# Image and text tokens through two window-attention blocks, a time mix and 16 experts: attention reordered, MLP gain folded, experts taken in pairs

**Profile.** How to read it: one execution, slowest core, us unless ns; L and a number is a source line. 1 busy time by engine, 2 the same in 40 slices (tenths; PEclk the granted TensorE clock), 3 DMA queues, 4 the chain that set the end, 5 groups by cost and what they waited for, 6 DMA issues and landing times. The chain is left out here.

```text
span 7250.4 us, 179381 instructions
## 1 busy us (share of the span) xinstructions
PE 6187.3 (85%) x63491; PEld 3811.4 (53%) x63491; DVE 4766.1 (66%) x9521; ACT 3330.0 (46%) x6232; POOL 3049.3 (42%) x3036
## 2 busy tenths in 40 slices
PE   7799999998879888889887666669999999999998
PEld 2366666665446666666544222235555555555555
DVE  2476666676446666666645799966666666666666
ACT  4444444445764444444477566633333333333333
POOL 6433333331003333333300687755555555555555
PEclk7799999999989999999999888879999999999999
DMA  3100000000000000000000000000000000000000
GB/s 38 24 1 1 1 1 1 1 1 2 0 9 1 2 1 1 1 1 1 2 0 0 2 1 1 1 11 8 8 8 6 8 8 8 8 6 8 8 8 9
DMA packets 19752, 37.73 MB, mean 5 GB/s; under 512 B 6114, under 2 KB 11074, under 8 KB 18976
## 3 DMA queue, kind: packets, MB, share of 16 engines
q0 software_dynamic: 6336, 5.69, 1.1%
q1 hardware_dynamic: 12768, 22.48, 1.0%
HBM read 14.99 MB, written 13.16 MB: 4 GB/s over the span
## 5 line engine op out<-in xcount | busy, mean ns | idle before, releaser
L1695 POOL TENSOR_TENSOR moe_acc<-moe_acc,moe_scaled 128x512 f32<-128x512 f32 x816 | 1041.5, 1276 | 1111.9 <-DVE moe_scaled L1628 1080.1
L504 POOL TENSOR_TENSOR scores<-scores,rmax 128x392 f32<-128x392 f32 x768 | 648.9, 845 | 1905.4 <-DVE rmax L771 1905.4
L663 ACT ACTIVATE pt<-pt_ps 98x512 f32<-98x512 f32 x1024 | 613.0, 599 | 1485.0 <-PE pt_ps L581 1479.7
L1518 ACT ACTIVATE moe_hidden<-moe_phid,moe_b 128x512 f32<-128x512 f32 x816 | 561.5, 688 | 1349.6 <-PE moe_phid L1418 1341.0
L1429 PEld LDWEIGHTS moe_pout<-moe_w,moe_hidden 128*64 128x64 f32 x26112 | 847.9, 140 | 527.7 <-issue 292.2
L1418 PE MATMUL moe_phid<-moe_h,moe_w 64*128 64x512 f32 x3264 | 954.8, 662 | 98.6 <-issue 97.8
L1429 PE MATMUL moe_pout<-moe_w,moe_hidden 128*64 128x64 f32 x26112 | 967.3, 228 | 28.1 <-DVE moe_hidden L1622 23.6
L1628 DVE TENSOR_TENSOR moe_scaled<-moe_pout,moe_wt 128x512 f32<-128x512 f32 x816 | 557.0, 683 | 432.7 <-PE moe_pout L1429 432.7
L1622 DVE TENSOR_SCALAR moe_hidden<-moe_phid,moe_b 128x512 f32<-128x512 f32 x816 | 605.6, 742 | 351.0 <-PE moe_phid L1418 350.0
L766 DVE TENSOR_TENSOR scores<-pscore,score_bias 128x392 f32<-128x392 f32 x1024 | 577.1, 564 | 295.2 <-PE pscore L566 282.6
L566 PE MATMUL pscore<-kx,qbd 64*128 64x196 f32 x4096 | 627.2, 383 | 50.7 <-issue 37.3
(11 more groups left out here) (220 smaller groups left out, 10385.7 us busy)
## 6 DMA issues: line engine op xcount, KB each, us to landing
fused_out<-moe_result SPq DMA_DIRECT2D x102, 126.0 KB
txt_rows<-in_tables,txt_ids POOLq DMA_INDIRECT x198, 3.3
patches<-in_patches SPq DMA_DIRECT2D x16, 196.0 KB, 3.3
score_bias<-in_amask SPq DMA_DIRECT2D x2, 784.0 KB
moe_w<-in_w SPq DMA_DIRECT2D x1, 1024.0 KB, 4.8
attn_w<-in_attn_w SPq DMA_DIRECT2D x2, 320.0 KB
moe_w<-in_w SPq DMA_DIRECT2D x1, 512.0 KB, 5.2
scores<-in_relbias SPq DMA_DIRECT2D x2, 196.0 KB
```

The costliest lines, as they stand in the source:

```text
L504: nc.gpsimd.tensor_tensor(scores[:, w % 4, :, :], scores[:, w % 4, :, :], rmax[:, w % 4, :].unsqueeze(2).broadcast_to([P, NH, WIN]), ALU.s ...
L663: nc.scalar.activation(pt[:, v % 2, :, :].rearrange("p g q -> p (g q)"), pt_ps[0:2 * WIN, :], ACT.Exp).then_inc(pt_out, 1)
L1518: nc.scalar.activation(hidden[:, e % 2, 0, :], phid[:, i % 3, 0:N], ACT.Relu, bias=b1[:, e:e + 1]).then_inc(hidden_act, 1)
L1695: nc.gpsimd.tensor_tensor(acc[:, buf, :, :], acc[:, buf, :, :], scaled[:, e % 2, :, :], ALU.add).then_inc(acc_out, 1)
```

**Old kernel.**

- median of three runs: 7245.1 us
- profiled execution, its own time: 7252.19 us
- its span: 7250.4 us
- PE, DVE, ACT, POOL busy: 85%, 66%, 46%, 42%
- mean granted TensorE clock: 0.93
- stretch 340 to 1745 us (attention, block 0): PE, DVE, ACT busy: 1276.58, 963.94, 656.77 us
- stretch 1745 to 2130 us (MLP, block 0): PE, DVE, ACT busy: 302.57, 189.02, 279.88 us
- stretch 2130 to 3650 us (attention, block 1): PE, DVE, ACT busy: 1345.97, 1000.25, 694.69 us
- stretch 5200 to 7250 us (most of the experts): PE, DVE, ACT busy: 1878.43, 1353.88, 672.14 us

**Reference program.**

```python
# twice, on 16 images of 56 x 56 tokens with 64 channels; windows of 7 x 7, 8 heads
h = layernorm(x, n1g, n1b)
q, k, v = split(windows(h) @ qkv_w.T + qkv_b)
x = x + unwindow(softmax(q * s @ k.T + rpb + mask) @ v @ proj_w.T + proj_b)
y = layernorm(x, n2g, n2b)
x = x + gelu(y @ w1.T + b1) @ w2.T + b2
...
# on all 16 x 3213 tokens: every expert is computed, the best two of 16 are weighed
x = layernorm(h)
w = softmax(top2(x @ gate_w + gate_b))
moe = sum_e w[e] * (relu(x @ w1[e] + b1[e]) @ w2[e] + b2[e])
h = h + layernorm(x + moe) * gamma + beta
```

**Change tried.** In attention, the query and key projections of the next strip come after the transposes and value products of slot 4, the second half of the values goes from slot 2 to slot 3, and the output's second transpose and its projection come one slot later. In the MLP the norm's gain goes into the up weights and its shift into the bias, once per block; the up product becomes a plain float32 product of 64 rows per image, and two image pairs make one turn of 16 strips. In the experts stage TensorE goes up, up, down, down; the up results have four banks, for which the banks of the centred chunk and of the transposed tokens become one; the accumulator's first sum is one accumulation group; the gate product is made in column halves; and the loop takes four chunks.

```diff
 # attention, TensorE: ahead() loses its w == 4 part, which becomes project(n)
-                    if w == 2:
+                    if w == 3:
                         pe.wait_ge(ofm_act, at(n - 1, 2, 1))
                         pe.wait_ge(ofm_dve, at(n - 1, 2, 1))
                         values(n, 1, pf)
...
+                if last is False and w == 4:
+                    project(n + 1)
-                if not first and w in (0, HALF):
+                if not first and w in (0, HALF + 1):
...
-                if w == 6 and not first:
+                if w == W - 1 and not first:
 # MLP, TensorE
-                        nc.tensor.matmul(pup[:, i, 0:N], upparts[:, 0, cols], parts[:, s, b, :],
-                                         start=True, stop=False)
-                        nc.tensor.matmul(pup[:, i, 0:N], upparts[:, 1, cols], parts[:, s, b, :],
-                                         start=False, stop=True).then_inc(up_mm, 1)
+                        rows = slice(C * b, C * b + C)
+                        nc.tensor.matmul(pup[:, 2 * half + b, 0:N], upg[rows, P * half:P * half + P], hn[rows, s, :],
+                                         start=True, stop=True).then_inc(up_mm, 1)
 # MLP, ScalarE: the Identity activation with gain and shift goes
-                        nc.scalar.activation(hn[:, c % 2, :], normed[:, c % 2, :], ACT.Identity,
-                                             bias=kit.col(f"n2b{layer}"), scale=kit.col(f"n2g{layer}")).then_inc(hn_out, 1)
 # MLP, VectorE: the split goes
-                            nc.vector.tensor_copy(parts[half, c, b, :], hn[half, c % 2, :]).then_inc(hi_out, 1)
...
-                            nc.vector.tensor_tensor(parts[other, c, b, :], hn[half, c % 2, :],
-                                                    parts[half, c, b, :].bitcast(F32), ALU.subtract).then_inc(lo_out, 1)
+            nc.vector.tensor_scalar(upg[:, :], up[:, :], kit.col(f"n2g{layer}"), None, ALU.mult).then_inc(upg_out, 1)
...
+                    nc.vector.tensor_tensor(hn[:, c, :], pcen[:, c % 4, 0:N], rstd[:, c % 2, :], ALU.mult).then_inc(hn_out, 1)
 # experts
-        pcen, pvar, pturn, phid, pout = ps("pcen", 512), ps("pvar", 512), ps("pturn", 512), ps("phid", 3, 512), ps("pout", 2, 512)
+        pcen, pvar, phid, pout = ps("pcen", 512), ps("pvar", 512), ps("phid", 2, 2, 512), ps("pout", 2, 512)
+        pturn = pcen
...
-                    nc.tensor.matmul(dst, h[:, buf, b], kit.ident[:, :], start=True, stop=False)
-                    done = nc.tensor.matmul(dst, wtt[:, b], w2b[:, :], start=False, stop=True)
+                    nc.tensor.matmul(dst[k], h[:, buf, b], kit.ident[:, :], start=(k == 0), stop=False)
+                for k, b in enumerate(blocks):
+                    done = nc.tensor.matmul(dst[k], wtt[:, b], w2b[:, :], start=False, stop=(k == NBLK - 1))
...
-                for e in range(E + 1):
+                for e in range(0, E + 2, 2):
                     if e < E:
                         up(j, buf, e)
+                        up(j, buf, e + 1)
                         if left:
                             ahead(e, j + 1, 1 - buf)
+                            ahead(e + 1, j + 1, 1 - buf)
                     if e > 0:
+                        down(j, e - 2)
                         down(j, e - 1)
```

More of the change, by code:

```diff
@@ L555, in ahead, with project @@
                     values(n, 0, pb)
+            def project(n):
+                pe.wait_ge(hn_out, at(n, 1, 1))
+                nc.tensor.matmul(pb[:, 0:N], weights[:, 1, :], hn[:, :, 0, :], start=True, stop=True).then_inc(k_mm, 1)
+                nc.tensor.matmul(pa[:, 0:N], weights[:, 0, :], hn[:, :, 0, :], start=True, stop=True).then_inc(q_mm, 1)
             def slot(n, buf, w, where, first, last):
@@ L619, in _ @@
             for w in range(W):
+                if w == 5:
+                    project(0)
                 ahead(0, w)
@@ L666, in slot @@
                     ahead(n + 1, 1 - buf, w)
-                if not first and w in (1, HALF + 1):
+                if not first and w in (1, HALF + 2):
                     g = w // HALF
@@ L674, in slot @@
                     done.then_inc(ofm_act, 1)
-                if not first and w == 6:
+                if not first and w == W - 1:
                     act.wait_ge(proj_mm, at(n - 1, 1, 1))
@@ L777, in slot @@
                                                 ALU.subtract).then_inc(shifted_dve, 1)
-                if last is not None and w in (0, 3):
-                    values(n, buf, w // 3)
+                if last is not None and w in (0, 4):
+                    values(n, buf, w // 4)
                 if last is False:
@@ L792, in mlp @@
     N, K = STRIP, STRIPS
+    S = 2 * K
     with ExitStack() as ctx:
@@ L797, in mlp, with strip @@
         sems = lambda names: [sem(n) for n in names.split()]
-        up = sb("up", [P, 4 * C])
+        up, upg = sb("up", [P, 4 * C]), sb("upg", [P, 4 * C])
         down = sb("down", [P, 2, C])
[L800 to L805, removed]
+        b1 = sb("b1", [P, 2])
+        sq, logv, rstd = (sb(n, [P, 2, N]) for n in ("sq", "logv", "rstd"))
+        hn = sb("hn", [P, S, N])
         gel = sb("gel", [P, 2, 4, N])
-        pcen, pvar, pdown = ps("pcen", 4, 512), ps("pvar", 2, 512), ps("pdown", 512)
+        pcen, pvar, pdown = ps("pcen", 4, 512), ps("pvar", 2, 512), ps("pdown", 2, 512)
         pup = pcen
[L810 to L813, removed]
+        weights_in, shift_mm, upg_out, b1_out = sems("weights_in shift_mm upg_out b1_out")
+        cen_mm, var_mm, up_mm, down_mm = sems("cen_mm var_mm up_mm down_mm")
+        sq_out, logv_out, rstd_out, gelu_out, hn_out, stream_out = sems("sq_out logv_out rstd_out gelu_out hn_out stream_out")
         block = ctx.enter_context(nc.Block())
+        def strip(t, s):
+            return kit.stream[:, bass.ds(2 * t + s // K, 1), s % K * N:(s % K + 1) * N].rearrange("p a n -> p (a n)")
         @block.sync
@@ L824, in _ @@
             pe.wait_ge(weights_in, 32)
[L825 to L835, removed]
+            for half in (0, 1):
+                nc.tensor.matmul(pdown[:, 0, half:half + 1], up[0:C, P * half:P * half + P],
+                                 kit.cols[0:C, CI[f"n2b{layer}"]:CI[f"n2b{layer}"] + 1], start=True, stop=True).then_inc(shift_mm, 1)
@@ L836, in variance, with center @@
+            pe.wait_ge(upg_out, 1)
+            pe.wait_ge(b1_out, 2)
+            def center(t, s):
+                pe.wait_ge(hn_out, at(t, S, s - 3))
+                nc.tensor.matmul(pcen[:, s % 4, 0:N], kit.center[:, :], strip(t, s), start=True, stop=True).then_inc(cen_mm, 1)
+            def variance(t, c):
+                pe.wait_ge(sq_out, at(t, S, c + 1))
+                pe.wait_ge(logv_out, at(t, S, c - 1))
                 nc.tensor.matmul(pvar[:, c % 2, 0:N], kit.average[:, :], sq[:, c % 2, :],
@@ L857, in go_down, with turn @@
                     for b in (0, 1):
-                        done = nc.tensor.matmul(pdown[C * b:C * b + C, 0:N], down[:, half, :], gel[:, c % 2, 2 * half + b, :],
-                                                start=(half == 0), stop=(half == 1))
+                        done = nc.tensor.matmul(pdown[C * b:C * b + C, c % 2, 0:N], down[:, half, :],
+                                                gel[:, c % 2, 2 * half + b, :], start=(half == 0), stop=(half == 1))
                 done.then_inc(down_mm, 1)
[L862 to L867, removed]
+            def turn(t, before):
+                pe.wait_ge(gelu_out, at(t, 4 * S, 0))
+                for s in range(S + 1):
+                    if s < S:
+                        center(t, s)
@@ L868, in pair @@
                     if s == 1 and before is not None:
-                        go_down(before, K - 1)
+                        go_down(before, S - 1)
                     if s >= 1:
[L871 to L874, removed]
+                        variance(t, s - 1)
+                pe.wait_ge(hn_out, at(t, S, S))
+                for s in range(S):
+                    go_up(t, s)
@@ L875, in pair @@
                     if s >= 1:
[L876 to L881, removed]
+                        go_down(t, s - 1)
+            turn(0, None)
+            with pe.Fori(0, PAIRS // 2 - 1) as t:
+                turn(t + 1, t)
+            go_down(PAIRS // 2 - 1, S - 1)
         @block.scalar
         def _(act):
-            open_all(act, sq_out, logv_out, rstd_out, hn_out, gelu_out)
@@ L886, in _ @@
-            with act.Fori(0, PAIRS) as p:
+            open_all(act, sq_out, logv_out, rstd_out, gelu_out)
+            with act.Fori(0, PAIRS // 2) as t:
                 act.preload_act_table_set(LN_EXP)
[L888 to L891, removed]
+                for s in range(S + 2):
+                    if s < S:
+                        act.wait_ge(cen_mm, at(t, S, s + 1))
+                        act.wait_ge(var_mm, at(t, S, s - 1))
@@ L917, in _ @@
         def _(dve):
```

(97 more changed lines are left out.)

66 lines of the change are left out of this document (27 added, 39 removed).

**Outcome.** New time over old: 0.960, so faster.

The kernel now takes 6947.4 us (median of three runs, 6939.17 to 6955.22), 0.960 of the time before, interval [0.956, 0.965]: 298 us less, 107 us more than the 6,840 forecast.

The account below looks back on a forecast made before the run. TensorE was taken to bound attention and experts, VectorE the MLP's normalising half. Attention 130, MLP 120, pairs 165 and gate halves with shared sum 15 made 430 us; with a little held back, 6,840 us, between 6,700 and 7,010.

Parts of the forecast that it names:

- a gain from the experts: Experts stage: pairs 165 us and gate halves with the shared sum about 15 us, 180 us forecast.
- Pairs halve the changes: 0.4 us per pair, 8 pairs, 51 chunks, 165 us: Experts, TensorE: each change between up and down phases costs about 0.2 us; pairing experts halves the changes, saving 165 us.
- some 25 us held back for new waits on VectorE: Experts: a little held back from the 430 us sum, as VectorE serves two experts' work and the routing in order.
- its strongest way to the other side: MLP up products not overlapping, 165 us, VectorE routing stalling pairs, 204 us, no attention gain: near 7,490 us; slower 0.04.
- Gate halves and the shared sum add about 15 us: Experts: the gate product in halves and the shared sum together save about 15 us beside the pairs.
- the 1.0 counted: Attention: most of TensorE's waits for normalised strip and output columns close, 1.0 us on each of 128 strips, 130 us.
- the part held back for waits for the source strip: Attention: some of the closed 0.9 and 0.55 us waits per strip turns into source-strip waits, leaving 1.0 us gained.
- The pace of the norm: MLP norm: folding the gain takes VectorE's 2.44 us per strip to ScalarE's some 1.7 us, 95 us over 128 strips.
- The turns of two pairs, counted at 25 us: MLP: eight drains and pairs of table loads fewer save about 25 us.
- The up products, as plain float32 on row halves: MLP, TensorE: the up products in plain float32 on row halves cost about what they did before.
- the rival that feared 165 us from row halves that don't overlap: MLP: plain float32 up products do not overlap, 1.3 us per strip, 165 us; part of the slower case, slower 0.04.

**Why the prediction missed the experts and held elsewhere.**

The kernel became 298 us faster, from attention (170 us) and the MLP (150 us), while **taking the experts in pairs cost 272 us**: with the pairs alone undone, and all else of the change kept, the kernel took 6676 us in place of 6947. The forecast of 6,840 us, with a range that holds the time, had the direction right but rested on a gain from the experts that didn't come. That the time still lies in the range is luck: the rest of the experts' change, counted at 15 us, gave 249. With the 15 alone the time would have come near 7,180 us, if the parts add.

**The step that failed** is "Pairs halve the changes: 0.4 us per pair, 8 pairs, 51 chunks, 165 us", with only some 25 us held back for new waits on VectorE. The saving by itself is real: a pair that waits for nothing takes 3.93 us, where two single experts took 4.28; that is 0.35 us for the 0.4 counted, or 143 us over 8 pairs and 51 chunks. The Trainium skill, page "TensorEngine Tiling (Array Packing)", section "Key Properties", says that a change of tiling mode drains TensorE; the trace agrees, with 0.35 us a pair for two changes fewer. What failed is that TensorE was taken to be the limit in the new order too. The books of the experts stage, from the trace (TensorE's busy time, its waits with no releaser, that is, in which the profile shows nothing that it waited for, and its waits for other engines, without the 14 us at the stage's start):

| us | stage | busy | no releaser | for others |
|---|---|---|---|---|
| before | 2437 | 2230 | 98 | 85 |
| after | 2460 | 2016 | 36 | 386 |
| pairs undone | 2188 | 2081 | 36 | 47 |

From before to after: 214 us less work, 62 less of the second kind, and 301 more waiting, together +25; the stage's span grew by 23. Between the last two rows pairs spare 66 us of busy time, at a granted clock of 0.96 against 0.98, and add 339 of waiting. A busy time that falls while the stage grows is the mark of waiting on results of other engines; none of these was full either, as VectorE, the busiest, worked 1764 of the 2460 us. The forecast did name the danger, as its strongest way to the other side: VectorE stalling the pairs by 4 us a chunk. Three waits came to 372 us, 7.3 us for each of 51 chunks.

**How pairs make the waits.** Two results now arrive at once, so VectorE does two ReLUs and two weighings, and then the routing of two slots stands just when GpSimd is at its two sums of 1.28 us each. Operations of 0.28 us take up to 1.37 there; the ones that are hit worst went from a mean of 278 ns to 1345 and 1304, and VectorE's busy time in the stage grew by 161 us. The Trainium skill, page "SBUF — State Buffer", section "Who interferes with whom", says that a VectorE instruction with two inputs in SBUF contends with a GpSimd instruction that reads SBUF, over a port pair that is an exclusive lock, and that issue order decides which of the two blocks. The trace agrees: started 0.02 us ahead of a sum, an operation took its usual 0.29 us and the sum took 1.41 in place of 1.27; started behind it, its twin took 1.37 and ended with the sum, 0.15 us behind. Cutting the sum to an eighth of its columns, with the pairs kept, gave back 297 us, more than undoing the pairs.

The stretching isn't all of it. With the routing moved ahead of the weighings, VectorE's busy time fell to 1612 us, near the 1602 of before, and the experts still took 2508 us. TensorE's waits for other engines fell by 87 us, but it now waited 191 us, up to 3.9 at a time, for the turned weights, which ScalarE copies only after tokens that wait for GpSimd's closing result of the chunk, and that stands in GpSimd's queue behind sums in bursts. Behind one of these waits the granted clock was 0.50, and over the stage TensorE's busy time for the same work grew by 133 us, 85 of it in the products that follow these waits. That took the 87 and more. ScalarE's wait for the closing result went from 39.5 us before to 400.9 after, and to 39.3 with the pairs undone; by itself it is no price, as with the cut sum it was still 262.1 in a stage of 2164 us.

With VectorE expert by expert and only TensorE in pairs the stage took 2373 us, 88 less than after, 184 more than with both undone, and VectorE's 1552 us busy show that the stretching the pairs added was gone. So the cost is shown to come from the pairs, and stretching alone doesn't carry it: about a third goes when VectorE's order is undone first, two thirds when TensorE's follows. How those two thirds divide between the late closing chain and results that simply come two at a time is not settled, since no run took away one of them alone. Nor did any run give the pairs more banks, though one pair of ups fills all four and the next must wait for its ReLUs.

**Mis-sized: the rest of the experts.** "Gate halves and the shared sum add about 15 us" was far too small: with the pairs undone the stage lies 249 us under that of before. By the books above, 149 us of this is busy time, 61 waits with no releaser and 38 waits for other engines. The two parts that were priced gave 103 us: the accumulator's start sum took 119.8 us of TensorE in place of 201.2, the gate 34.0 in place of 55.8. The norm's centring took 66.0 in place of 79.4. TensorE's waits with no releaser fell from 97.8 us (23 times) to 36.4 (11 times) with a loop of four chunks, and the loop alone put back to two, in a kernel that also had the values back in their old slot, cost the stage 69.6 us for 12 turns, of which 39.4 are such waits and 25.9 busy time that may be run to run. The prediction had no term for the loop. The Trainium skill, page "Runtime: NRT & Kernel Launch", section "Instruction fetch mechanics", says that a taken branch out of the present window forces a fetch before execution goes on. The trace agrees, with 3.3 us of idle TensorE for each turn more: in each of the 11 waits with the loop of four, and of the 23 with the loop of two, the DMA records show one 16 KB transfer of instruction queue q8 and one or two of 8 KB on q14, and 12 turns more put 24 more packets on q8 (301 for 277). Which engine the transfers served, the records do not say. Some of the rest is clock: granted 0.95 before, 0.98 with the pairs undone, in the same stage.

**Attention, right in kind, 40 us too small.** The two waits that the sum was built on, for the normalised strip and for the output columns, were 58.7 and 32.1 us in block 1 and 58.7 and 24.2 in block 0. They closed to 1.9 us and to none in each: 170 us in all, which is the 170.5 us gained, or 1.33 us per strip for the 1.0 counted. What was mis-sized is the part held back for waits for the source strip, which didn't grow (37.0 us to 34.5 in block 1, 9.5 to 6.2 in block 0). The prediction gave the credit to two moves together. With the projections put back in their old place both waits stayed closed and attention lost nothing. With the values put back the wait for the output columns returned whole (21.8 and 33.6 us), while that for the normalised strip stayed at 1.9. So the later values close the wait for the output columns, and either move without the other keeps that for the normalised strip closed; the output's later slot was in both runs and wasn't tried alone. In stage time the values put back cost 17 and 12 us of the 79 and 92, in one run, where runs of the same attention code differ by 11 to 13.

**MLP, right, 30 us too small.** The pace of the norm was forecast at 1.7 us a strip, with ScalarE as the next limit, and came to 1.62 with ScalarE as the limit: 0.82 us on 128 strips, 105 us, for the 95. The turns of two pairs, counted at 25 us, are worth 38: with one pair a turn the MLPs lost 18.3 and 20.0 us. The up products, as plain float32 on row halves, cost no more: up and down of a strip went from 3.10 to 2.99 us, 14 us in all. These three parts add to 157 us, where the stages show 149.9. So the rival that feared 165 us from row halves that don't overlap didn't come.

**What to carry to other kernels.**

Fewer phase changes on the busiest engine are worth their price only if the engines that feed it still deliver in time: before grouping work in pairs, lay the queue of each of the others out slot by slot and ask which result comes in a burst and what stands behind it. After a change, compare busy time and waits of the bounding engine stage by stage: less busy time and a longer stage is a new wait, and undoing one part alone tells whose. In this kernel an operation beside a long GpSimd operation cost up to nearly five times its price (1345 ns for 278), so a reordering on VectorE is costed with what GpSimd does at that moment.

**What the runs showed of the hardware that was not expected.**

- A VectorE operation with two inputs on 128x128 elements takes 0.28 us alone and up to 1.37 us beside a GpSimd add of 1.27 us; the scalar operation on 128x8 elements that makes the routing's denominator has a mean of 155 ns beside a thin sum, 315 before and 969 after.
- Work on TensorE that follows its waits can run at half pace: the same eight products took 1.16 us with the pairs undone and 2.08 us behind a wait of 3.88 us. The granted clock of the two stretches was 1.00 and 0.50, the clock's two levels of 2.4 and 1.2 GHz; over the stage it was 0.98 and 0.89.
- Twelve turns more of a loop cost 69.6 us, at most 5.8 us a turn. Of that 3.3 is TensorE idle with no releaser, and each such wait has a 16 KB transfer of an instruction queue in it; most of the rest is busy time, which differed by 20 us between two runs of the same experts code.
- The same experts code took 2460 and 2484 us in two runs, and the embedding 273 or 296 us whatever the kernel: differences of 1% in a stage of a single run carry no conclusion.
